# Pair products of a recommendation tower: four loads by stages, and turns in front of their jobs

**Trace summary.** The page is one execution under the profiler, slowest core; times in us unless marked ns, Lnnn a source line. Parts: engine busy times, 40 slices in busy tenths (PEclk is TensorE's granted clock), DMA queues, the critical chain, the costliest instruction groups (busy, mean ns, idle before and its releaser), DMA issues.

```text
span 63.1 us, 1045 instructions; the slowest of 8 cores (61.6 to 63.1 us)
## 1 busy us (share of the span) xinstructions
PE 34.0 (54%) x337; PEld 19.1 (30%) x337; DVE 27.8 (44%) x63; ACT 23.2 (37%) x158; POOL 36.0 (57%) x54
## 2 busy tenths in 40 slices
PE   0000000022202209999996576955899978969950
PEld 0000000001101108632642113212338446949910
DVE  0100000000000000669989999699999869520110
ACT  5201000011011011300896999639949918401010
POOL 1088778868877810417962999989976927000000
PEclk9999999999999999999999999999999999555555
DMA  0669999998999999999999650000000000000000
GB/s 0 45 109 212 325 296 299 310 293 295 342 343 344 342 302 299 314 304 324 325 357 344 268 202 22 0 0 0 10 5 0 0 0 0 0 0 0 10 0 0
DMA packets 4121, 10.48 MB, mean 166 GB/s; under 512 B 787, under 2 KB 1171, under 8 KB 3988
## 3 DMA queue, kind: packets, MB, share of 16 engines
q1 hardware_dynamic: 3604, 9.89, 50.0%
q0 software_dynamic: 512, 0.53, 3.8%
HBM read 10.41 MB, written 0.00 MB: 165 GB/s over the span
## 4 chain that ended last, share of the span: by engine, by line
POOL 31%; PE 27%; DVE 16%; DMA 14%; issue 7%; ACT 0%; DVEq 0%
POOL x L301 17%; PE product L331 13%; DMA x<-tables,rows_sb 11%; DVE weighted L512 11%; POOL weighted L309 9%; POOL weighted L312 6%; PE product L396 5%; PE product L435 3%; DMA ids_sb<-ids 3%; DVE z L530 3%; PE tower_ps L396 2%; PE product L381 1%; DVE weighted L496 1%; PE product L351 1%; PE tower_ps L323 1%
## 5 line engine op out<-in xcount | busy, mean ns | idle before, releaser
L331 PE MATMUL product<-k_sb,x_t 64*64 64x64 f32 (+6 forms) x232 | 19.2, 455 | 3.8 <-issue 3.5
L454 ACT ACTIVATE weighted<-weighted 128x64 f32<-128x64 f32 x71 | 17.2, 244 | 5.4 <-DVE weighted L512 3.4
L301 POOL DMA_INDIRECT x<-tables,rows_sb x16 | 15.3, 953 | 6.7 <-issue 4.0
L309 POOL TENSOR_TENSOR weighted<-weighted 128x256 f32<-128x256 f32 (+3 forms) x17 | 13.0, 764 | 9.4 <-DVE weighted L516 5.3
L512 DVE TENSOR_TENSOR weighted<-product,x 128x768 f32<-128x768 f32 (+3 forms) x17 | 15.8, 934 | 0.2
L454 ACT ACTIVATION_READ_ACCUMULATOR weighted<-weighted 128x1 f32 x71 | 13.3, 187 | 0.0
L516 DVE TENSOR_TENSOR weighted<-product,x 128x512 f32<-128x512 f32 (+1 forms) x2 | 1.9, 958 | 21.5 <-PE product L331 21.5
L331 PEld LDWEIGHTS product<-k_sb,x_t 64*64 64x64 f32 x232 | 7.8, 157 | 10.9 <-issue 9.6
L323 PE MATMUL turned<-cst,x 128*128 128x128 f32 x4 | 1.7, 416 | 16.9 <-DMA x<-tables,rows_sb 16.9
L312 POOL TENSOR_TENSOR weighted<-weighted 128x128 f32<-128x128 f32 (+3 forms) x17 | 8.0, 473 | 1.3
L530 DVE TENSOR_REDUCE z<-weighted 128x4 f32<-128x256 f32 (+5 forms) x25 | 7.9, 325 | 1.6 <-POOL weighted L312 1.4
(11 more groups left out here) (31 smaller groups left out, 16.2 us busy)
## 6 DMA issues: line engine op xcount, KB each, us to landing
k_sb<-pairs SPq DMA_DIRECT2D x8, 384.0 KB, 15.5
k_sb<-pairs SPq DMA_DIRECT2D x5, 512.0 KB, 11.7
w_sb<-w SPq DMA_DIRECT2D x1, 1024.0 KB, 18.8
k_sb<-pairs SPq DMA_DIRECT2D x3, 320.0 KB, 12.5
k_sb<-pairs SPq DMA_DIRECT2D x1, 544.0 KB, 17.5
w_sb<-w SPq DMA_DIRECT2D x1, 512.0 KB, 19.2
k_sb<-pairs SPq DMA_DIRECT2D x1, 448.0 KB, 14.2
x<-tables,rows_sb POOLq DMA_INDIRECT x16, 7.3
```

The costliest lines, as they stand in the source:

```text
L301: pool.indirect_dma_start(x[:, s, :], None, tables, bass.IndirectOffsetOnAxis(ap=rows_sb[:, s:s + 1].bitcast(U32), axis=0),).then_inc(slot ...
L309: pool.tensor_tensor(weighted[:, own, 0:EMB // 2], weighted[:, own, 0:EMB // 2], weighted[:, own, EMB // 2:], ALU.add).then_inc(halves_don ...
L331: return pe.matmul(product[c * ROWS:(c + 1) * ROWS, j % NP, r * BANK + col * EMB:r * BANK + (col + n) * EMB], x_t[rows, slot // 2, half * ...
L454: op = act.activation(weighted[:, b, :], weighted[:, b, :], ACT.Copy, accum_out=z[:, Z_FIRST + b:Z_FIRST + b + 1])
```

**Timings so far.**

| what | value |
|---|---|
| time, median of 3 runs | 65.58 us (65.31 to 68.1) |
| time of the profiled execution | 65.31 us |
| its span on the slowest core (core 1) | 63.1 us |
| spans of the eight cores | 61.6 to 63.1 us |
| busy: PE, DVE, ACT, POOL | 34.0, 27.8, 23.2, 36.0 us |
| moved by DMA | 10.48 MB |
| chain that ended last: POOL, PE, DVE, DMA | 31%, 27%, 16%, 14% |

**Reference program.**

```python
e = jnp.stack([tbl_f[ids[:, f]] for f in range(32)], axis=1)     # (512, 32, 64)
row_idx, col_idx = np.triu_indices(32, k=1)                      # 496 pairs of fields
p, q = e[:, row_idx, :], e[:, col_idx, :]
z = jnp.einsum('bpe,fpe,bpf->bp', p, kernel, q)                  # kernel (64, 496, 64)
h = jnp.concatenate([z, dense_ctx], axis=1)                      # (512, 512)
h = jnp.maximum(h @ W_top1 + b_top1, 0.0)
h = jnp.maximum(h @ W_top2 + b_top2, 0.0)
return h @ W_top3                                                # (512, 1)
```

**Patch.** The 20 loads of `k_sb` become four: the blocks of stages 1 and 2 (28 blocks), 3 and 4 (64), 5 and 6 (95), and 7 (61). The first is issued at once, the second when slot 0 has landed, the third when slot 3 has, the fourth when slot 7 has. The weights of the layers, three loads before, are one. Each stage is turned before a job named in a table, stages 0 and 1 before job 0, stage 7 before job 17; ScalarE has a table of its own for its copies. Folding on GpSimd begins with stage 4; the sums of unfolded jobs follow one job later on VectorE, those of folded jobs three jobs later. ScalarE sums a job as soon as it is weighed, and takes a few more blocks of the jobs before stage 6.

```diff
-LOAD_BLOCKS, LOAD_MOST = 12, 18
-LOADS = [0]
-for _j in range(1, len(JOBS)):
-    if FIRST[_j] - FIRST[LOADS[-1]] >= LOAD_BLOCKS or FIRST[_j + 1] - FIRST[LOADS[-1]] > LOAD_MOST:
-        LOADS.append(_j)
-LOADS.append(len(JOBS))
-BIAS_AFTER = 1
+LOAD_FROM_STAGE = (1, 3, 5, 7)
+LOADS = [min(j for j in range(len(JOBS)) if JOBS[j].stage >= t) for t in LOAD_FROM_STAGE] + [len(JOBS)]
+LOAD_AFTER_SLOT = (None, 0, 3, 7)
+BIAS_AFTER = 3
 NP = 3
-ACT_LAG = NP + 1
-HALVE_LAG = 2
-SUMS_FROM_STAGE = 3
-TURNS_FIRST = 6
-TURN_LATER = (5, 10)
+FOLDS_FROM_STAGE = 4
+DIRECT_LAG, FOLD_LAG = 1, 3
 SUMS_AT_ONCE = 2
+TURN_BEFORE = (0, 0, 2, 3, 7, 9, 13, 17)
+COPY_BEFORE = (0, 0, 2, 3, 4, 8, 10, 14)
@@ act_blocks
-    return (JOBS[j].blocks * 3 + 5) // 10
+    return (JOBS[j].blocks * 3 + 4) // 8 if JOBS[j].stage < 6 else (JOBS[j].blocks * 3 + 5) // 10
@@ folded
-    return JOBS[j].form == "wide" and j < len(JOBS) - LAST_WHOLE
+    return JOBS[j].form == "wide" and JOBS[j].stage >= FOLDS_FROM_STAGE and j < len(JOBS) - LAST_WHOLE
+def sum_lag(j):
+    return FOLD_LAG if folded(j) else DIRECT_LAG
@@ turned_before
-    return [t for t in range(STAGES) if (0 if t < TURNS_FIRST else TURN_LATER[t - TURNS_FIRST]) == j]
+    return [t for t in range(STAGES) if TURN_BEFORE[t] == j]
@@
-Z_COPY_AT = tuple(j + 1 for j in Z_TURN_AT)
+Z_COPY_BEFORE = tuple(j - NP for j in Z_TURN_AT)
@@ SyncE
                 for c in range(len(LOADS) - 1):
+                    if c:
+                        sp.wait_ge(slot_in[LOAD_AFTER_SLOT[c]], 16)
                     a, b = (FIRST[LOADS[c + k]] * EMB for k in range(2))
                     sp.dma_start(k_sb[:, a:b], pairs[a * P:b * P].rearrange("(p n) -> p n", p=P)).then_inc(k_in[c], 16)
...
-                sp.dma_start(w1_sb[:, :, :], w1).then_inc(w1_in, 16)
-                sp.dma_start(w2_sb[:, :, :], w2).then_inc(w2_in, 16)
-                sp.dma_start(last_sb[:, :], last).then_inc(last_in, 16)
+                sp.dma_start(tower_sb[:, :], tower).then_inc(tower_in, 16)
@@ ScalarE
-                for j in range(len(JOBS) + ACT_LAG):
-                    for t in turned_before(j):
-                        copy_stage(t)
-                    if j in Z_COPY_AT:
-                        copy_z(Z_COPY_AT.index(j))
-                    if j >= ACT_LAG:
-                        sum_up(j - ACT_LAG)
+                for j in range(len(JOBS)):
+                    for t in range(STAGES):
+                        if COPY_BEFORE[t] == j:
+                            copy_stage(t)
+                    if j in Z_COPY_BEFORE:
+                        copy_z(Z_COPY_BEFORE.index(j))
+                    sum_up(j)
@@ VectorE
                     weigh(j)
-                    if job_sums(j):
-                        for _ in range(SUMS_AT_ONCE):
-                            if to_sum and to_sum[0] <= j - HALVE_LAG:
-                                sum_up(to_sum.pop(0))
+                    for _ in range(SUMS_AT_ONCE):
+                        if to_sum and to_sum[0] <= j - sum_lag(to_sum[0]):
+                            sum_up(to_sum.pop(0))
```

More of the change, by code:

```diff
@@ L141, in act_blocks @@
         return 0
-    return (JOBS[j].blocks * 3 + 5) // 10
+    return (JOBS[j].blocks * 3 + 4) // 8 if JOBS[j].stage < 6 else (JOBS[j].blocks * 3 + 5) // 10
 def folded(j):
-    return JOBS[j].form == "wide" and j < len(JOBS) - LAST_WHOLE
+    return JOBS[j].form == "wide" and JOBS[j].stage >= FOLDS_FROM_STAGE and j < len(JOBS) - LAST_WHOLE
 def z_cols(a, b):
     return slice(Z_FIRST + a, Z_FIRST + b)
-def job_sums(j):
-    return JOBS[j].stage >= SUMS_FROM_STAGE
+def sum_lag(j):
+    return FOLD_LAG if folded(j) else DIRECT_LAG
 def first_job(t):
@@ L180 @@
 C_ALL = C_DENSE + DENSE // 2
-L_W3 = 0
+L_W3 = W1_TILES * N1 + N1 // P * N2
 L_FOLD = L_W3 + P
-L_ALL = L_FOLD + ROWS
+T_ALL = L_FOLD + ROWS
 R_B2 = N1
@@ L194, in w1_tiles, with tower_program @@
     return [(0, 1), (2,), (3,)][t]
-def tower_program(nc, ids, tables, small, biases, pairs, w1, w2, last, out):
+def tower_program(nc, ids, tables, small, biases, pairs, tower, out):
     with ExitStack() as ctx:
@@ L219, in tower_program @@
         z_t = sb("z_t", [P, W1_TILES, ROWS])
-        w1_sb = sb("w1_sb", [P, W1_TILES, N1])
-        w2_sb = sb("w2_sb", [P, N1 // P, N2])
+        tower_sb = sb("tower_sb", [P, T_ALL])
         h1 = sb("h1", [P, N1 // P * ROWS])
-        last_sb = sb("last_sb", [P, L_ALL])
         h2_w3 = sb("h2_w3", [P, P])
@@ L239, in tower_program @@
         eye = cst[:, C_EYE:C_EYE + P]
+        w1_sb = tower_sb[:, 0:W1_TILES * N1].rearrange("p (k n) -> p k n", n=N1)
+        w2_sb = tower_sb[:, W1_TILES * N1:L_W3].rearrange("p (k n) -> p k n", n=N2)
         ids_in = sem("ids_in")
@@ L246, in tower_program @@
         biases_in = sem("biases_in")
-        w1_in = sem("w1_in")
-        w2_in = sem("w2_in")
-        last_in = sem("last_in")
+        tower_in = sem("tower_in")
         stage_turned = sem("stage_turned")
@@ L414, in _ @@
                     if j == LAYER_1_AT[0]:
-                        pe.wait_ge(w1_in, 16)
+                        pe.wait_ge(tower_in, 16)
                     if j in LAYER_1_AT:
@@ L429, in _ @@
                 layer_1(2, 1)
-                pe.wait_ge(w2_in, 16)
                 for g in range(N1 // P):
@@ L439, in _ @@
                 pe.wait_ge(y_parts, 1)
-                pe.matmul(y_ps, y_part[:, :], last_sb[:, L_FOLD:L_FOLD + ROWS], start=True, stop=True)\
+                pe.matmul(y_ps, y_part[:, :], tower_sb[:, L_FOLD:L_FOLD + ROWS], start=True, stop=True)\
                     .then_inc(y_done, 1)
@@ L552, in _ @@
                 dve.tensor_scalar(h1[:, 2 * ROWS:], h1_ps[1], 0.0, None, ALU.max).then_inc(h1_high_ready, 1)
-                dve.wait_ge(last_in, 16)
+                dve.wait_ge(tower_in, 16)
                 dve.wait_ge(h2_done, 1)
-                dve.scalar_tensor_tensor(h2_w3[:, :], h2_ps, 0.0, last_sb[:, L_W3:L_W3 + P], ALU.max, ALU.mult,
+                dve.scalar_tensor_tensor(h2_w3[:, :], h2_ps, 0.0, tower_sb[:, L_W3:L_W3 + P], ALU.max, ALU.mult,
                                          accum_out=y_part[:, :]).then_inc(y_parts, 1)
@@ L605, in _layout @@
         ])[None, :],
-        "w1": w1_in[np.concatenate([w1_row[a:a + n].T.reshape(-1, P) for a, n in Z_TILES]).T],
-        "w2": np.asarray(inputs["W_top2"]).reshape(N1 // P, P, N2).transpose(1, 0, 2),
-        "last": np.concatenate([
+        "tower": np.concatenate([
+            w1_in[np.concatenate([w1_row[a:a + n].T.reshape(-1, P) for a, n in Z_TILES]).T].reshape(P, -1),
+            np.asarray(inputs["W_top2"]).reshape(N1 // P, P, N2).transpose(1, 0, 2).reshape(P, -1),
             np.repeat(np.asarray(inputs["W_top3"]).reshape(N2 // P, P), ROWS, axis=0),
@@ L638 @@
     out = nc.dram_tensor("out", (ROWS, 1), F32, kind="ExternalOutput").ap()
-    tower_program(nc, dram["ids"], dram["tables"], dram["small"], dram["biases"], dram["pairs"], dram["w1"], dram["w2"], dram["last"], out)
+    tower_program(nc, dram["ids"], dram["tables"], dram["small"], dram["biases"], dram["pairs"], dram["tower"], out)
     r = run_bass_kernel_spmd(nc, cores, core_ids=list(range(CORES)))
```

**Effect.** Slower: a run takes 3.2% more time than it did.

The changed kernel took 68.33 us (median of 12 runs, 67.32 to 69.4), against 67.18 us for the kernel before in the same comparison. Some executions of either kernel take longer, often with a lower granted clock on the cores of one die; over the others the ratio is 1.032, with a 95% interval of 1.024 to 1.041: 3.2% slower. The profiled execution took 69.35 us, with a span of 66.9 us on the slowest core.

What follows compares the result with a forecast made beforehand. The prediction took the kernel to be bound by its own order, an early idle stretch and then a VectorE chain. Minus 9 us at best, less 1 to 2 us, gave minus 7.5 us: 58.0 us, range 54.5 to 62.5 us.

Steps and rivals of the forecast that it cites:

- TensorE and VectorE idle until 24 us, and the work can start early: Early stretch: about 11 us idle, VectorE doing nothing from 12 to 24 us; jobs of stages 1 to 4 can run there.
- Minus 9 us for stage 5, weighed at 27 to 29 us and not at 36.00 us: First weighing of stage 5: blocks of stages 1 to 6 arrive by about 27 us; gain 9 us at best.
- The two waits of SyncE between loads, 1 to 2 us of idle queue each: Load queue: two waits, each an estimated 1 to 2 us idle, move arrival of stages 1 to 6 from about 24 to 27 us.
- 1 to 2 us for gathers behind larger packets: Gathers during the loads: standing behind larger packets, together with denser sums, takes 1 to 2 us off the gain.
- The rate of VectorE sets the rest: After stage 5 is first weighed: VectorE's rate sets what follows, nearly unchanged; busy 5.47 of 6 us from 40 to 46 us.
- The end runs at the lower clock as before: End of the kernel: granted clock 0.50; its fall comes earlier with the work, so the end costs the same.
- The way to the other side: Gathers wait for most of a load, slots 10 to 15 land past 35 us, clock falls: about 66 us; slower given 0.06.

**Why the prediction was wrong.**

I predicted 58.0 us (54.5 to 62.5) and gave 0.86 to a gain of over 2%. Measured were 68.33 us, 3.2% slower than before.

**The main cause.** With the turns in front of their jobs, TensorE's products begin at about 10.5 us and not at 24 us, and so while GpSimd is still making gathers, which it does until 22.3 us. On cores 4 to 7 TensorE's signals of finished products are then held back, for the last time until about 25 to 26 us: on core 7 the second job, multiplied by 12.07 us, was weighed at 25.82 us, on core 2 at 12.86 us. I call this delay the stop. Core 7 ended at 66.9 us, core 2 at 58.1 us. With turns early, the 20 small loads and sixteen gathers the kernel took 70.34 us. With eight gathers in place of sixteen (half the slots filled by plain copies) there was no stop, the median span of cores 4 to 7 fell from 67.0 to 58.7 us, that of cores 0 to 3 stayed near 58.5 us, and the kernel took 62.47 us. With twelve it took 64.25 us and the stop ended near 20 us. With 7.2 MB of the loads left out and all sixteen gathers the stop was as long as ever, and the kernel took 69.02 us. By what path the gathers hold the signals back is not shown.

**Step by step.**

- *TensorE and VectorE idle until 24 us, and the work can start early.* Right about the idle time: the first product moved from 24.09 us on core 1 before to 11.48 us on that core, and the first weighing from 25.29 to 12.67 us. The step that failed was next to it, and unspoken: that TensorE's work costs the same in that stretch as later, on every core. I read one core, and one in which TensorE did next to nothing in the stretch (2.52 of 12 us). Nor could the old trace show much of it: its core 7 weighed the first job 2.61 us after the first product started and its core 1 1.20 us, a difference of 1.4 us that I hadn't looked for.
- *Minus 9 us for stage 5, weighed at 27 to 29 us and not at 36.00 us.* Wrong even on the cores without the stop. Core 2 weighed it at 34.29 us. The term measured 1.7 us. The blocks came as I had reckoned, those of stages 5 and 6 at 27.67 us on core 2 for 27 us. But I took their arrival as the only bound and left out the chain through the engines at each stage: turn, copy by ScalarE, product, weighing, then ScalarE's sums, which in program order stand in front of the next stage's copy. From the weighing of stage 2 to that of stage 5, core 1 of the kernel before took 8.57 us (27.43 to 36.00) and core 2 of the changed kernel 13.83 us (20.46 to 34.29). It isn't data that makes the difference: with the rows cut to 4 KB, and so with prompter gathers, core 1 took 14.06 us, and with most loads left out 14.05 us. Data held back only the start, since stage 2 waited for slot 5, which landed at 17.51 us on core 2. Core 1 of the kernel with most loads left out, in the timeline:

```profile
13.31 1.99 PE L339 MATMUL product<-k_sb,x_t 64*64 64x256 f32 x16 [1.08 <-ACT x_t L454]
...
15.36 1.23 DVE L523 TENSOR_TENSOR weighted<-product,x 128x1024 f32<-128x1024 f32 x1 [2.48 <-PE product L339]
...
18.06 0.26 ACT L454 ACTIVATE x_t<-tower_ps 128x128 f32<-128x128 f32 x1
...
18.46 3.27 PE L339 MATMUL product<-k_sb,x_t 64*64 64x384 f32 x32 [2.76 <-ACT x_t L454]
20.08 0.96 DVE L519 TENSOR_TENSOR weighted<-product,x 128x768 f32<-128x768 f32 x1 [3.17 <-PE product L339]
```

  One job of stage 2 and the first of stage 3 are weighed 4.7 us apart, though the first takes 1.23 us: VectorE waits for a product, that for ScalarE's copy, and that for the sums. Stage 5 is held in the same way on core 2 of the changed kernel: its product starts at 33.46 us, right after ScalarE's copy at 33.06 us, which ran behind six sums.
- *The two waits of SyncE between loads, 1 to 2 us of idle queue each.* This was an estimate, and only the first wait shows. On core 2 of the changed kernel the DMA rate, in slices of 1.45 us, goes 326, 241, 61, 186, 327 GB/s; behind that it stays at 260 GB/s or more until the last slices of the loads.
- *1 to 2 us for gathers behind larger packets.* The mechanism was right, and in the changed kernel so was the size: cutting the rows to 4 KB gave cores 0 to 3 a median span shorter by 1.7 us. Much of the effect is hidden there, since stage 1 needs only slots 0 to 3. In the kernel before, the four loads alone moved the first product of core 1 from 24.09 to 27.84 us and the median spans from 62.5 to 69.0 us.
- *The rate of VectorE sets the rest.* It held: from 34 to 46 us on core 2 of the changed kernel VectorE was busy 11.64 of 12 us. But cores 0 to 3 ended only 3.7 us earlier for a start some 13 us earlier.
- *The end runs at the lower clock as before.* The granted clock was 0.58 from 58 to 67 us on core 7 of the changed kernel, and 0.50 from 54 to 58 us on core 1 of the kernel before. It isn't where the loss lies: on core 5 of the changed kernel it was 1.00 from 50 us to the end, and that core still took 65.1 us.
- *The way to the other side* that I named, with 66 us, was gathers standing behind most of a load, slots 10 to 15 landing only past 35 us. The gathers did land late (slot 10 at 27.96 us and slot 15 at 35.90 us on core 2), but with small loads and gathers as prompt as before the kernel still took 70.34 us. The time came out near my rival's for a reason that I hadn't listed.

**What to carry to other kernels.**

Pulling work into an idle stretch puts it beside what runs there. Look first at what is active in the stretch, here GpSimd issuing indirect DMAs, and test the overlap on all cores, because four that gain don't help when the other four lose. Compare cores within one execution: a signal that is late on one die and prompt on the other, for the same instructions, can't be read from the slowest core alone. And where stages hand over through an engine that also does bulk work in program order, the stages run one behind the other, as here from stage 2 to stage 5. To put the short hand-over operation ahead of that work is the thing to try; no run here did.

**What was not expected of the hardware.**

- While GpSimd makes gathers, one each 1.21 to 1.25 us, the other engines of cores 4 to 7 hear up to 14 us late that TensorE has finished products, and cores 0 to 3 hear it at once, in every kernel here with early products. TensorE's own records (32 matmuls in 1.56 us) don't show it; only those that wait for it do.
- It takes both the gathers and the products. In the kernel before, on core 7, five turns between 11.69 and 22.11 us were each copied within 0.5 us, with gathers made until 22.2 us. In the changed kernel job 0 was weighed 1.7 to 2.1 us after its product started on cores 4 to 7, not much over the 1.2 us of the other cores, and only what came behind it was late. On core 4 a turn at 18.57 us, behind a late job, was heard at once, and the next product was late again. No run here varied how many matmuls stand together.
- The Trainium skill, SBUF — State Buffer, section Who interferes with whom, says that PE and ACT never wait on anyone. That sentence is about the ports of SBUF, and the runs say nothing against it there; for TensorE's completions on cores 4 to 7 they show a delay that comes and goes with the gathers.
- In the same stretch and on the same cores the trace itself is thin: of the 16 increments of slot 5's landing 16 were recorded on core 0 of the changed kernel and 5 on core 7. In the kernel before it is so as well (1 of 16 on core 7). On core 7 the landings are recorded in full again from about 26 us with sixteen gathers, 21 us with twelve and 15 us with eight. So records and signals may share a path that is congested on that die, and the recording may have a part in the delay. No run here had it off; that stays open, as does why it is these four cores. What is shown is the dependence on the gathers, not the path.
